# The experts' second biases: from a product on TensorE to eight steps on VectorE

## The chip, the cores and the metric

The program runs on all 8 cores of one Trainium2 chip, four to a die (cores 0 to 3, cores 4 to 7). Each core works alone on 2 of the 16 sequences, 128 tokens of 128 features; there is no exchange between cores. The metric is the device time of the slowest core. Before the change it is 88.29 us, the median of 3 runs (88.19 to 88.39).

## What is computed

Four attention blocks follow one another: self- and cross-attention with an MLP, cross-attention with an MLP, a top-10 token attention, and a last block with self-attention, cross-attention and a mixture of experts. The change lies in the mixture. Cut to that part, the reference is

```python
h = _ln(x, ln_g, ln_b)
logits = h @ rw.T + rb
vals, idx = jax.lax.top_k(logits, K)            # K = 2 of E = 8 experts
gates = jax.nn.softmax(vals, axis=-1)
h1 = gelu(einsum('nd,efd->enf', hf, fc1_w) + fc1_b[:, None, :])
eo = einsum('enf,edf->end', h1, fc2_w) + fc2_b[:, None, :]
mixed = (gathered * gates_f[..., None]).sum(axis=1)
return x + mixed
```

The kernel computes all 8 experts for all tokens, and gives those that were not chosen a gate of zero. So the result is `x + sum over e of gate_e * (h1_e @ W2_e) + sum over e of gate_e * b2_e`. The last sum is what the change moves.

## The kernel before

Every engine has one stream of instructions in the order of the code; engines wait for one another on semaphores. All weights are loaded by SyncE's queue at the start, in the order of their use (lines 277 to 294), the experts' last; five of these transfers count on the semaphore `moe`, and ScalarE, VectorE and TensorE wait for all five before the mixture.

The mixture is a pipeline over 8 experts, each with its hidden layer in four pieces of 128 (`CH` = 4):

- TensorE makes a hidden piece, `ps_s[:, c]` from `feat` and `moe1_sb` (line 1152). It alternates: the output product of expert e, piece c (line 1162, from `hid_e` and `moe2_sb`), then the hidden piece c of expert e + 1. Output sums lie in two banks by turns, `ps_q` for even experts and `ps_k` for odd ones. From expert 2 on it first waits for `mixed` to reach e - 1, as the bank must have been read.
- ScalarE applies Gelu to each hidden piece (line 549).
- VectorE mixes: line 782 for expert 0, line 784 for the others, `mix[e+1] = ps_e * gates[:, e] + mix[e]`. Ahead of that it computes the gates from the logits (lines 758 to 771).

The stream `x` is turned to tokens by partitions once, with the identity, into `ps_stream` (the bank `ps_u`, line 1146). That accumulation stays open. After the last piece of expert 2's round TensorE turns the gates (line 1169, 128 x 8 to 8 x 128 in `ps_x`), ScalarE copies them to `gates_t` (line 556), and after expert 4's round TensorE multiplies `gates_t` by the 8 x 128 tile of biases `moe_b2_sb` into the open sum (line 1172). Ahead of expert 6's mix VectorE adds `ps_stream` to the mix so far (line 778). The last mix (expert 7) is written out by SyncE (line 296).

An fp32 matmul appears in the trace as two matrix instructions ("x2" in a row of the chain). The trace writes `moe_sb` for `moe1_sb` and `moe2_sb`, and `moe_b_sb` for `moe_b2_sb`.

Of the kernel before, what the change touches and what calls it, by code (L numbers as in the profile page):

```python
# [10 lines left out]
ALU = mybir.AluOpType  # L11
# [6 lines left out]
P = 128  # L18
D = 128
# [13 lines left out]
EXPERTS = 8  # L33
# [73 lines left out]
def build(nc, x_in, ctx_in, weights, w2t_in, mlp_w, moe_w1, moe_w2, moe_b2, router_w, cols, moe_cols, early, late, out):  # L107
    with ExitStack() as ctx:
        def sb(name, shape, dt=F32):
            return ctx.enter_context(nc.sbuf_tensor(name, shape, dt))  # L110

        def sem(name):
            return ctx.enter_context(nc.semaphore(name))
# [3 lines left out]
        mlp_sb = sb("mlp_sb", [P, len(MLPS), 2, FF])  # L117
        moe1_sb = sb("moe1_sb", [P, EXPERTS, FF])
        moe2_sb = sb("moe2_sb", [P, EXPERTS, CH, D])
        moe_b2_sb = sb("moe_b2_sb", [EXPERTS, D])  # L120
        router_sb = sb("router_sb", [P, EXPERTS])
        cols_sb = sb("cols_sb", [P, len(COLS)])
        moe_cols_sb = sb("moe_cols_sb", [P, MOE_N])
# [2 lines left out]
        centre, ident, mean_of = sb("centre", [P, P]), sb("ident", [P, P]), sb("mean_of", [P, P])  # L126
# [13 lines left out]
        x_first, stream, stream_next = sb("x_first", [P, P]), sb("stream", [P, P]), sb("stream_next", [P, P])  # L140
# [30 lines left out]
        logits, rank8, gates = sb("logits", [P, EXPERTS]), sb("rank8", [P, EXPERTS]), sb("gates", [P, EXPERTS])  # L171
# [1 line left out]
        cmp_before = sb("cmp_before", [P, EXPERTS, EXPERTS])  # L173
        half_chosen, chosen_logits, tanh_e = sb("half_chosen", [P, EXPERTS]), sb("chosen_logits", [P, EXPERTS]), sb("tanh_e", [P, EXPERTS])
        middle, minus_middle = sb("middle", [P, 1]), sb("minus_middle", [P, 1])
        gates_t = sb("gates_t", [EXPERTS, P])
        mix = sb("mix", [P, EXPERTS + 1, D])

        ps_s = ctx.enter_context(nc.psum_tensor("ps_s", [P, BANKS, 512], F32))
        ps_x = ctx.enter_context(nc.psum_tensor("ps_x", [P, 512], F32))  # L180
# [3 lines left out]
        ps_centred, ps_stream, ps_variance = ps_x[:, 0:P], ps_u[:, 0:P], ps_k[:, 0:P]  # L184
# [41 lines left out]
        folds_act_copied = sem("folds_act_copied")  # L226

        logits_ready, middle_ready, tanh_ready, gates_ready = sem("logits_ready"), sem("middle_ready"), sem("tanh_ready"), sem("gates_ready")
        gates_turned, gates_copied, last_ready = sem("gates_turned"), sem("gates_copied"), sem("last_ready")
        expert_hidden, expert_active, expert_out, mixed = sem("expert_hidden"), sem("expert_active"), sem("expert_out"), sem("mixed")  # L230
        dve_chain, pool_chain, out_done = sem("dve_chain"), sem("pool_chain"), sem("out_done")

# [42 lines left out]
        @block.sync  # L275
        def _(sp):
            sp.dma_start(x_first[:, :], x_in).then_inc(x_loaded, 16)
            sp.dma_start(early_sb[:, :], early).then_inc(early_loaded, 16)
            sp.dma_start(ctx_sb[:, :], ctx_in).then_inc(ctx_loaded, 16)
            sp.dma_start(w_sb[:, 2:5, :], weights[:, 2:5, :]).then_inc(w_loaded["sa0"], 16)  # L280
            sp.dma_start(w_sb[:, 5:10, :], weights[:, 5:10, :]).then_inc(w_loaded["ca0"], 16)
            sp.dma_start(w2t_sb[:, :], w2t_in).then_inc(w_loaded["ff0"], 16)
            sp.dma_start(mlp_sb[:, 0], mlp_w[:, 0]).then_inc(w_loaded["ff0"], 16)
            sp.dma_start(w_sb[:, 10:14, :], weights[:, 10:14, :]).then_inc(w_loaded["ca1"], 16)
            sp.dma_start(mlp_sb[:, 1], mlp_w[:, 1]).then_inc(w_loaded["ff1"], 16)
            sp.dma_start(w_sb[:, 14:19, :], weights[:, 14:19, :]).then_inc(w_loaded["ca2"], 16)
            sp.dma_start(w_sb[:, 19:24, :], weights[:, 19:24, :]).then_inc(w_loaded["sa3"], 16)
            sp.dma_start(w_sb[:, 24:29, :], weights[:, 24:29, :]).then_inc(w_loaded["ca3"], 16)
            moe = w_loaded["moe"]
            sp.dma_start(moe_cols_sb[:, :], moe_cols).then_inc(moe, 16)  # L290
            sp.dma_start(router_sb[:, :], router_w).then_inc(moe, 16)
            sp.dma_start(moe_b2_sb[:, :], moe_b2).then_inc(moe, 16)
            sp.dma_start(moe1_sb[:, :, :], moe_w1).then_inc(moe, 16)
            sp.dma_start(moe2_sb[:, :, :, :], moe_w2).then_inc(moe, 16)
            sp.wait_ge(mixed, EXPERTS)
            sp.dma_start(out, mix[:, EXPERTS, :]).then_inc(out_done, 16)
            sp.wait_ge(out_done, 16)
# [101 lines left out]
        def _(act):  # L399
# [143 lines left out]
            for e in range(EXPERTS):  # L543
                if e >= 2:
                    act.wait_ge(expert_out, e - 1)
                for c in range(CH):
                    i = MOE_COLS.index((e, c))
                    act.wait_ge(expert_hidden, CH * e + c + 1)
                    nc.scalar.activation(hid_e[:, e % 2, c, :], ps_s[:, c, 0:P], ACT.Gelu,  # L549
                                         bias=moe_cols_sb[:, i:i + 1]).then_inc(expert_active, 1)  # L550
                if e == 1:
                    act.wait_ge(middle_ready, 1)
                    nc.scalar.activation(tanh_e[:, :], logits[:, :], ACT.Tanh, bias=minus_middle[:, :]).then_inc(tanh_ready, 1)
                if e == 3:
                    act.wait_ge(gates_turned, 1)
                    nc.scalar.copy(gates_t[:, :], ps_x[0:EXPERTS, P:2 * P]).then_inc(gates_copied, 1)


        @block.vector
        def _(dve):  # L560
            v = nc.vector
            chain = [0]

            def link(ins):

                chain[0] += 1
                ins.then_inc(dve_chain, 1)
                dve.wait_ge(dve_chain, chain[0])
# [205 lines left out]
            last = None  # L774
            for e in range(EXPERTS):
                if e == EXPERTS - 2:
                    dve.wait_ge(last_ready, 1)
                    link(v.tensor_tensor(mix[:, 0, :], ps_stream, last, ALU.add))
                    last = mix[:, 0, :]
                dve.wait_ge(expert_out, e + 1)  # L780
                if last is None:
                    v.tensor_scalar(mix[:, e + 1, :], ps_e[e % 2][:, 0:D], gates[:, e:e + 1], None, ALU.mult).then_inc(mixed, 1)
                else:
                    v.scalar_tensor_tensor(mix[:, e + 1, :], ps_e[e % 2][:, 0:D], gates[:, e:e + 1], last, ALU.mult, ALU.add).then_inc(mixed, 1)
                dve.wait_ge(mixed, e + 1)
                last = mix[:, e + 1, :]

# [2 lines left out]
        def _(pe):  # L790
            mm = nc.tensor.matmul
# [351 lines left out]
            variance("moe")  # L1143

            pe.wait_ge(stream_copied, len(JOINS))
            mm(ps_stream, stream[:, :], ident[:, :], start=True, stop=False)
            pe.wait_ge(w_loaded["moe"], 80)
            keep_warm(WARM_ROOT["moe"], ps_s[:, 3])
            pe.wait_ge(feat_ready, 4)
# [1 line left out]
            def expert_in(e, c):  # L1151
                mm(ps_s[:, c, 0:P], moe1_sb[:, e, c * P:(c + 1) * P], feat[:, :], start=True, stop=True).then_inc(expert_hidden, 1)  # L1152
# [4 lines left out]
            for e in range(EXPERTS):  # L1157
                if e >= 2:
                    pe.wait_ge(mixed, e - 1)
                for c in range(CH):  # L1160
                    pe.wait_ge(expert_active, CH * e + c + 1)
                    ins = mm(ps_e[e % 2][:, 0:D], hid_e[:, e % 2, c, :], moe2_sb[:, e, c, :], start=(c == 0), stop=(c == CH - 1))  # L1162
                    if c == CH - 1:
                        ins.then_inc(expert_out, 1)
                    if e + 1 < EXPERTS:
                        expert_in(e + 1, c)
                if e == 2:
                    pe.wait_ge(gates_ready, 1)
                    nc.tensor.transpose(ps_x[0:EXPERTS, P:2 * P], gates[:, :], ident[:, :]).then_inc(gates_turned, 1)
                if e == 4:  # L1170
                    pe.wait_ge(gates_copied, 1)
                    mm(ps_stream, gates_t[:, :], moe_b2_sb[:, :], start=False, stop=True).then_inc(last_ready, 1)


def shape_tables():
# [116 lines left out]
```

## Time and profile before

| | us |
|---|---|
| median of 3 runs | 88.29 (88.19 to 88.39) |
| the profiled execution | 88.94 |
| its span, slowest core (core 1) | 87.0 |
| spans of the 8 cores | 85.7 to 87.0 |
| TensorE busy in the span | 79.8 |
| ScalarE busy | 47.7 |
| VectorE busy | 43.5 |
| GpSimd busy | 20.9 |

The span runs from the first to the last instruction of a core; 1.9 us of the profiled execution lie outside it. The chain of work that ended last is followed back from the last instruction, at each step to what released it. A granted clock of 1.00 is TensorE's full 2.4 GHz. The mixture takes the last fifth of the span.

### The profile page before, as it was taken

The numbers are of one execution on the slowest core, as the hardware profiler recorded it, in microseconds if no ns is written. First come the engines' busy times: TensorE is split into PE (matmuls) and PEld (weight loads), VectorE is DVE, ScalarE is ACT, GpSimd is POOL, SyncE is SP. The second block draws the span as 40 slices with busy tenths as digits, with TensorE's granted clock in tenths as the row PEclk, the third lists the DMA queues.
The fourth block names the chain that finished last, engine by engine and source line by source line (L and its number), as shares of the span: only waits on it lengthen the run. The fifth ranks groups of instructions, "written<-read, shape, count | busy, mean of one in ns | idle before, by whom it ended". The sixth has DMA issues, their size and how long they took to land.

```text
span 87.0 us, 2468 instructions; the slowest of 8 cores (85.7 to 87.0 us)
## 1 busy us (share of the span) xinstructions
PE 79.8 (92%) x1001; PEld 62.5 (72%) x1001; DVE 43.5 (50%) x143; ACT 47.7 (55%) x144; POOL 20.9 (24%) x42
## 2 busy tenths in 40 slices
PE   5999899989987999989999889999999899999980
PEld 4659578756676976659667657765478799998970
DVE  2005697557665245670496569852961373111220
ACT  0524647623828761896865144612634988874650
POOL 3550632991007019007045620002000000000000
PEclk9999999999999999999999999999999999988899
DMA  1799899999999200000000000000000000000001
GB/s 26 152 234 288 223 308 362 269 316 354 316 320 331 117 8 0 0 8 0 0 0 0 8 0 0 0 0 8 0 8 0 0 0 0 0 0 8 0 0 30
DMA packets 2906, 8.03 MB, mean 92 GB/s; under 512 B 712, under 2 KB 1616, under 8 KB 2640
## 3 DMA queue, kind: packets, MB, share of 16 engines
q1 hardware_dynamic: 2464, 7.57, 27.8%
q10 hardware_dynamic: 432, 0.32, 1.8%
q8 instruction: 8, 0.13, 0.6%
q14 instruction: 2, 0.02, 0.1%
HBM read 7.82 MB, written 0.07 MB: 91 GB/s over the span
## 4 chain that ended last, share of the span: by engine, by line
PE 68%; DVE 18%; ACT 6%; issue 3%; POOL 2%; DVEq 0%; POOLq 0%
PE ps_s L1152 9%; PE ps_s L971 7%; PE ps_s L988 5%; PE ps_k L1162 5%; PE ps_s L795 5%; PE ps_q L1162 4%; DVE row_max L610 4%; PE ps_s L881 4%; PE ps_k L827 3%; DVE rden L634 3%; PE ps_x L813 2%; ACT shifted L446 2%; PE ps_k L819 2%; PE ps_x L804 2%; ACT root L414 2%
## 5 line engine op out<-in xcount | busy, mean ns | idle before, releaser
L549 ACT ACTIVATE hid_e<-ps_s,moe_cols_sb 128x128 f32<-128x128 f32 x32 | 11.4, 368 | 3.6 <-PE ps_s L1152 2.0
L1152 PE MATMUL ps_s<-feat,moe_sb 128*128 128x128 f32 x64 | 12.5, 286 | 0.3 <-DVE feat L594 0.3
L446 ACT ACTIVATE shifted<-ps_s,row_max 128x64 f32<-128x64 f32 x24 | 5.6, 315 | 9.5 <-DVE row_max L610 9.5
L610 DVE TENSOR_REDUCE row_max<-ps_s 128x4 f32<-128x256 f32 x24 | 9.0, 416 | 3.2 <-PE ps_s L881 3.2
L1152 PEld LDWEIGHTS ps_s<-feat,moe_sb 128*128 128x128 f32 x64 | 9.9, 201 | 0.6 <-DVE feat L594 0.6
L971 PE MATMUL ps_s<-ident,shifted 128*128 128x128 f32 x48 | 9.3, 297 | 0.5 <-ACT shifted L446 0.2
L454 ACT ACTIVATE probs_t<-ps_s 128x256 f32<-128x256 f32 x24 | 8.7, 386 | 1.8 <-PE ps_s L971 1.8
L405 ACT ACT_TABLE_LOAD x6 | 7.7, 1283 | 2.2 <-issue 2.1
L634 DVE RECIPROCAL rden<-ps_s 128x64 f32<-128x64 f32 x12 | 6.6, 558 | 3.6 <-PE ps_s L988 3.6
L881 PE MATMUL ps_s<-keys,queries 32*64 32x256 f32 x96 | 6.9, 386 | 1.1 <-ACT queries L527 0.4
L971 PEld LDWEIGHTS ps_s<-ident,shifted 128*128 128x128 f32 x48 | 5.0, 144 | 3.0 <-ACT shifted L446 1.1
L616 DVE TENSOR_TENSOR shifted<-ps_s,row_max 128x256 f32<-128x256 f32 x18 | 7.0, 415 | 0.0
L795 PE MATMUL ps_s<-zeros 128*32 128x256 bf16 x31 | 5.9, 344 | 0.9 <-POOL zeros L310 0.9
L418 ACT ACTIVATE squares<-ps_x 128x128 f32<-128x128 f32 x6 | 1.7, 278 | 9.1 <-PE ps_x L813 7.5
L1162 PE MATMUL ps_q<-moe_sb,hid_e 128*128 128x128 f32 x32 | 6.5, 288 | 0.0
L1162 PE MATMUL ps_k<-moe_sb,hid_e 128*128 128x128 f32 x32 | 6.1, 288 | 0.0
L881 PEld LDWEIGHTS ps_s<-keys,queries 32*64 32x64 f32 x96 | 3.2, 130 | 3.6 <-DVE queries L692 0.7
L331 POOL TENSOR_SCALAR stream_next<-stream,cols_sb 128x128 f32<-128x128 f32 x3 | 1.8, 605 | 15.5 <-DVE stream L574 15.5
L574 DVE TENSOR_TENSOR stream<-ps_u,stream_next 128x128 f32<-128x128 f32 x8 | 2.3, 289 | 6.0 <-PE ps_u L1103 2.3
L988 PE MATMUL ps_s<-probs_t,late_sb 128*32 128x64 f32 x192 | 5.1, 224 | 0.0
L1162 PEld LDWEIGHTS ps_q<-moe_sb,hid_e 128*128 128x128 f32 x32 | 5.1, 202 | 0.0
L1162 PEld LDWEIGHTS ps_k<-moe_sb,hid_e 128*128 128x128 f32 x32 | 4.9, 199 | 0.2
(227 smaller groups left out, 154.3 us busy)
## 6 DMA issues: line engine op xcount, KB each, us to landing
moe_sb<-in_moe_w SPq DMA_DIRECT2D x2, 2048.0 KB
w_sb<-in_weights SPq DMA_DIRECT2D x4, 320.0 KB, 9.7
mlp_sb<-in_mlp_w SPq DMA_DIRECT2D x2, 512.0 KB, 9.3
w2t_sb<-in_w2t SPq DMA_DIRECT2D x1, 256.0 KB, 6.4
w_sb<-in_weights SPq DMA_DIRECT2D x1, 256.0 KB, 9.0
w_sb<-in_weights SPq DMA_DIRECT2D x1, 192.0 KB, 5.0
late_sb<-in_late ACTq DMA_DIRECT2D x1, 152.0 KB, 4.5
w_sb<-in_weights ACTq DMA_DIRECT2D x1, 128.0 KB, 2.5
```

The source lines that it names most:

```text
L405: nc.scalar.preload_act_table_set(name)
L446: ins = nc.scalar.activation(shifted[:, ACT_BANK, keys_t], ps_s[:, ACT_BANK, keys_t], ACT.Identity, bias=row_max[:, ACT_BANK, t:t + 1])
L454: nc.scalar.activation(probs_t[:, b], both, ACT.Exp, scale=SCALE).then_inc(probs_ready, 1)
L549: nc.scalar.activation(hid_e[:, e % 2, c, :], ps_s[:, c, 0:P], ACT.Gelu, bias=moe_cols_sb[:, i:i + 1]).then_inc(expert_active, 1)
L610: v.tensor_reduce(row_max[:, b], scores[b % STRIPS], AX_X, ALU.max, negate=(b == ACT_BANK)).then_inc(row_max_ready, 1)
L634: v.reciprocal(rden[:, s], ps_s[:, s * STRIPS, 0:SEQ]).then_inc(den_inverted, 1)
L795: mm(bank[0:BLOCK_F, WARM_N:2 * WARM_N], zeros16[:, :].broadcast_to([P, BLOCK_F]), zeros16[:, :].broadcast_to([P, WARM_N]), start=True, st ...
L881: ins = mm(ps_s[h * SEQ:(h + 1) * SEQ, s * STRIPS + g, 0:SLOTS * SEQ], queries[r, s], keys[r, a, s].rearrange("p t k -> p (t k)"), start=n ...
L971: ins = nc.tensor.transpose(ps_s[:, b, at:at + HALVES * SEQ], shifted[:, b, j * BLOCK:(j + 1) * BLOCK], ident[:, :])
L988: ins = mm(ps_s[k * BLOCK_F:(k + 1) * BLOCK_F, s * STRIPS + (what is not None), 0:SEQ], cells[:, h * HALF_F:h * HALF_F + BLOCK_F], probs_t ...
L1152: mm(ps_s[:, c, 0:P], moe1_sb[:, e, c * P:(c + 1) * P], feat[:, :], start=True, stop=True).then_inc(expert_hidden, 1)
L1162: ins = mm(ps_e[e % 2][:, 0:D], hid_e[:, e % 2, c, :], moe2_sb[:, e, c, :], start=(c == 0), stop=(c == CH - 1))
```

## The change

The biases are laid out in memory for all 128 partitions (4 KB become 512 KB) and their transfer goes behind those of the experts' weights. The gates are no longer turned, copied and multiplied. In their place VectorE adds, two after each mix of the experts 1 to 4, `gated_b[i] = moe_b2_sb[i] * gates[:, i] + so far`, beginning with the turned stream in `ps_stream`. Ahead of expert 6's mix it adds the eighth of these sums to the mix. The identity product of the stream closes its accumulation and signals `stream_turned`.

```diff
-        moe_b2_sb = sb("moe_b2_sb", [EXPERTS, D])
+        moe_b2_sb = sb("moe_b2_sb", [P, EXPERTS, D])
...
-            sp.dma_start(moe_b2_sb[:, :], moe_b2).then_inc(moe, 16)
             sp.dma_start(moe1_sb[:, :, :], moe_w1).then_inc(moe, 16)
             sp.dma_start(moe2_sb[:, :, :, :], moe_w2).then_inc(moe, 16)
+            sp.dma_start(moe_b2_sb[:, :, :], moe_b2).then_inc(moe, 16)
...
-                if e == 3:
-                    act.wait_ge(gates_turned, 1)
-                    nc.scalar.copy(gates_t[:, :], ps_x[0:EXPERTS, P:2 * P]).then_inc(gates_copied, 1)
...
                 if e == EXPERTS - 2:
-                    dve.wait_ge(last_ready, 1)
-                    link(v.tensor_tensor(mix[:, 0, :], ps_stream, last, ALU.add))
+                    dve.wait_ge(bias_gated, EXPERTS)
+                    link(v.tensor_tensor(mix[:, 0, :], gated_b[:, EXPERTS - 1, :], last, ALU.add))
...
+                if 1 <= e < 5:
+
+                    for i in (2 * e - 2, 2 * e - 1):
+                        if i == 0:
+                            dve.wait_ge(stream_turned, 1)
+                            so_far = ps_stream
+                        else:
+                            dve.wait_ge(bias_gated, i)
+                            so_far = gated_b[:, i - 1, :]
+                        v.scalar_tensor_tensor(gated_b[:, i, :], moe_b2_sb[:, i, :], gates[:, i:i + 1], so_far, ALU.mult, ALU.add).then_inc(bias_gated, 1)
...
-            mm(ps_stream, stream[:, :], ident[:, :], start=True, stop=False)
+            mm(ps_stream, stream[:, :], ident[:, :], start=True, stop=True).then_inc(stream_turned, 1)
...
-                if e == 2:
-                    pe.wait_ge(gates_ready, 1)
-                    nc.tensor.transpose(ps_x[0:EXPERTS, P:2 * P], gates[:, :], ident[:, :]).then_inc(gates_turned, 1)
-                if e == 4:
-                    pe.wait_ge(gates_copied, 1)
-                    mm(ps_stream, gates_t[:, :], moe_b2_sb[:, :], start=False, stop=True).then_inc(last_ready, 1)
...
-        "moe_b2": a["L3_xattn_e_fc2_b"],
+        "moe_b2": np.broadcast_to(a["L3_xattn_e_fc2_b"][None], (P, EXPERTS, D)),
```

On TensorE, between the last output product of expert 4 (`ps_q`) and the second of expert 5 (`ps_k`), the order before was:

```order
L1162 MATMUL ps_q<-moe2_sb,hid_e 128x128 [waits expert_active]
L1152 MATMUL ps_s<-feat,moe1_sb 128x128
L1172 MATMUL ps_u<-moe_b2_sb,gates_t 128x128 [waits gates_copied]
L1162 MATMUL ps_k<-moe2_sb,hid_e 128x128 [waits expert_active,mixed]
L1152 MATMUL ps_s<-feat,moe1_sb 128x128
```

The same place after the change, where line 1162 has become 1169 and line 1152 has become 1159:

```order
L1169 MATMUL ps_q<-moe2_sb,hid_e 128x128 [waits expert_active]
L1159 MATMUL ps_s<-feat,moe1_sb 128x128
L1169 MATMUL ps_k<-moe2_sb,hid_e 128x128 [waits expert_active,mixed]
L1159 MATMUL ps_s<-feat,moe1_sb 128x128
L1169 MATMUL ps_k<-moe2_sb,hid_e 128x128 [waits expert_active]
```

The product of the gates and the biases is gone, and nothing has taken its place; the same holds for the turning of the gates two experts earlier.

On VectorE, from the gates to expert 3's mix, the order before was:

```order
L771 SCALAR_TENSOR_TENSOR gates<-tanh_e,half_chosen 128x8 [waits tanh_ready]
L782 TENSOR_SCALAR mix<-ps_q,gates 128x128 [waits expert_out,gates_ready]
L784 SCALAR_TENSOR_TENSOR mix<-ps_k,gates,mix 128x128 [waits expert_out,mixed]
L784 SCALAR_TENSOR_TENSOR mix<-ps_q,gates,mix 128x128 [waits expert_out,mixed]
L784 SCALAR_TENSOR_TENSOR mix<-ps_k,gates,mix 128x128 [waits expert_out,mixed]
```

The same stretch after the change (line 771 has become 768, 782 has become 779, 784 has become 781, and line 791 is the gated bias):

```order
L768 SCALAR_TENSOR_TENSOR gates<-tanh_e,half_chosen 128x8 [waits tanh_ready]
L779 TENSOR_SCALAR mix<-ps_q,gates 128x128 [waits expert_out,gates_ready]
L781 SCALAR_TENSOR_TENSOR mix<-ps_k,gates,mix 128x128 [waits expert_out,mixed]
L791 SCALAR_TENSOR_TENSOR gated_b<-moe_b2_sb,gates,ps_u 128x128 [waits stream_turned]
L791 SCALAR_TENSOR_TENSOR gated_b<-moe_b2_sb,gates,gated_b 128x128 [waits bias_gated]
L781 SCALAR_TENSOR_TENSOR mix<-ps_q,gates,mix 128x128 [waits expert_out,mixed]
L791 SCALAR_TENSOR_TENSOR gated_b<-moe_b2_sb,gates,gated_b 128x128 [waits bias_gated] x2
L781 SCALAR_TENSOR_TENSOR mix<-ps_k,gates,mix 128x128 [waits expert_out,mixed]
```

Each mix of the experts 1 to 4 now has two gated biases behind it, each of which waits for the one ahead of it; the first also reads the turned stream from the bank `ps_u`.

On SyncE's queue the last loads stood in this order before:

```order
L290 DMA moe_cols_sb<-in_moe_cols 128x40
L291 DMA router_sb<-in_router_w 128x8
L292 DMA moe_b2_sb<-in_moe_b2 8x128
L293 DMA moe1_sb<-in_moe_w1 128x4096
L294 DMA moe2_sb<-in_moe_w2 128x4096
```

And after the change:

```order
L290 DMA moe_cols_sb<-in_moe_cols 128x40
L291 DMA router_sb<-in_router_w 128x8
L292 DMA moe1_sb<-in_moe_w1 128x4096
L293 DMA moe2_sb<-in_moe_w2 128x4096
L294 DMA moe_b2_sb<-in_moe_b2 128x1024
```

The bias transfer is the last load of the program now, and 128 times as large.

## Rows read from the trace of the kernel before

**Rows 1.** The page: span, busy time of engines, chain's shares by engine.
```profile
span 87.0 us, 2468 instructions; the slowest of 8 cores (85.7 to 87.0 us)
PE 79.8 (92%) x1001; PEld 62.5 (72%) x1001; DVE 43.5 (50%) x143; ACT 47.7 (55%) x144; POOL 20.9 (24%) x42
...
PE 68%; DVE 18%; ACT 6%; issue 3%; POOL 2%; DVEq 0%; POOLq 0%
```

**Rows 2.** Chain that ended last, core 1, mixture: start us, length us, what.
```profile
68.15 1.16 PE ps_s L1152 x8
...
74.67 0.22 PE ps_s L1152 x2
75.00 0.22 PE ps_k L1162 x2
...
78.61 0.27 PE ps_s L1152 x2
78.88 0.48 PE ps_u L1172 x2
79.36 0.48 PE ps_k L1162 x2
...
84.67 0.35 DVE mix L784
```

**Rows 3.** Spans and granted clock of cores 1 and 4.
```profile
core 1: 87.0 us, clock 0.988
...
core 4: 85.7 us, clock 1.000
```

**Rows 4.** The same chain on core 4, around the product.
```profile
77.89 0.22 PE ps_s L1152 x2
78.11 0.41 PE ps_u L1172 x2
78.52 0.42 PE ps_k L1162 x2
78.94 0.22 PE ps_s L1152 x2
```

**Rows 5.** Windows, core 1: length, busy by engine, PEclk, DMA share, GB/s.
```profile
76.00:78.00 2.00, 2.00 (x19) 2.00 (x18) 0.35 (x1) 1.55 (x5) 0.00 (x0) 0.90 0.00 0
78.00:80.00 2.00, 2.00 (x14) 1.71 (x13) 0.35 (x1) 0.95 (x3) 0.00 (x0) 0.81 0.04 8
80.00:82.00 2.00, 2.00 (x17) 2.00 (x17) 0.42 (x2) 1.36 (x4) 0.00 (x0) 0.81 0.00 0
82.00:84.00 2.00, 2.00 (x19) 2.00 (x19) 0.57 (x2) 1.56 (x5) 0.00 (x0) 0.97 0.00 0
```

**Rows 6.** Timeline, core 1, VectorE and TensorE: start, length, engine, line, what, idle before.
```profile
73.00 0.35 DVE L784 SCALAR_TENSOR_TENSOR mix<-ps_k,gates,mix 128x128 f32<-128x128 f32 x1 [0.50 <-PE ps_k L1162]
...
74.79 0.35 DVE L784 SCALAR_TENSOR_TENSOR mix<-ps_q,gates,mix 128x128 f32<-128x128 f32 x1 [1.44 <-PE ps_q L1162]
...
76.62 0.39 PE L1162 MATMUL ps_q<-moe_sb,hid_e 128*128 128x128 f32 x2
...
81.55 0.35 DVE L784 SCALAR_TENSOR_TENSOR mix<-ps_k,gates,mix 128x128 f32<-128x128 f32 x1 [2.48 <-PE ps_k L1162]
...
81.93 0.29 DVE L778 TENSOR_TENSOR mix<-ps_u,mix 128x128 f32<-128x128 f32 x1
```

**Rows 7.** Line 592, a three-operand step from SBUF alone; GpSimd beside its first.
```profile
L592 DVE SCALAR_TENSOR_TENSOR feat_a<-centred_sb,cols_sb,root x2: 347/570/794, 27.1 to 52.0; 128x128 f32<-128x128 f32 x2
...
26.72 1.04 POOL L341 TENSOR_TENSOR keys<-keys_raw,early_sb 128x512 f32<-128x512 f32 x1
```

**Rows 8.** Timeline, core 1, ScalarE: the copy of the gates; Gelu on the page.
```profile
75.20 0.24 ACT L556 COPY gates_t<-ps_x 8x128 f32<-8x128 f32 x1
...
L549 ACT ACTIVATE hid_e<-ps_s,moe_cols_sb 128x128 f32<-128x128 f32 x32 | 11.4, 368 | 3.6 <-PE ps_s L1152 2.0
```

**Rows 9.** The page: transfer rate over the span in 40 slices.
```profile
GB/s 26 152 234 288 223 308 362 269 316 354 316 320 331 117 8 0 0 8 0 0 0 0 8 0 0 0 0 8 0 8 0 0 0 0 0 0 8 0 0 30
```

More of the change, by code:

```diff
@@ L175, in build @@
         middle, minus_middle = sb("middle", [P, 1]), sb("minus_middle", [P, 1])
-        gates_t = sb("gates_t", [EXPERTS, P])
+        gated_b = sb("gated_b", [P, EXPERTS, D])
         mix = sb("mix", [P, EXPERTS + 1, D])
@@ L228, in build @@
         logits_ready, middle_ready, tanh_ready, gates_ready = sem("logits_ready"), sem("middle_ready"), sem("tanh_ready"), sem("gates_ready")
-        gates_turned, gates_copied, last_ready = sem("gates_turned"), sem("gates_copied"), sem("last_ready")
+        stream_turned, bias_gated = sem("stream_turned"), sem("bias_gated")
         expert_hidden, expert_active, expert_out, mixed = sem("expert_hidden"), sem("expert_active"), sem("expert_out"), sem("mixed")
```

## The prediction

> **What bounds the kernel now.** I read the page first: TensorE is busy for 79.8 of 87.0 us and holds 68% of the chain that ended last [rows 1]. Then I followed that chain into the mixture of experts. There it is TensorE alone, without a gap, from the first hidden piece at 68.15 until the last mix at 84.67 [rows 2]. A step on TensorE in this stretch therefore moves the end by its full length, and a step on another engine moves it only if it makes TensorE wait.
>
> The pieces of the chain give the price of a normal step: one matmul takes 0.22 us at the full 2.4 GHz, and 0.27 us on core 1 in the stretch where the granted clock is 0.81 [rows 2]. The windows show that stretch: 0.90 in 76 to 78 us, 0.81 until 82, 0.97 after [rows 5]. On core 4 the clock is 1.000 throughout and the span 1.3 us shorter [rows 3]. So the slowest core carries a low-clock stretch, and the removed product lies in the middle of it.
>
> **What is removed from TensorE.** The turning of the gates: the hidden piece that starts at 74.67 ends at 74.89, and the next piece starts at 75.00 [rows 2], so the turning costs 0.11 us.
>
> The product of gates and biases: on core 1 its piece is 0.48 us long, and the expert product behind it also takes 0.48 where its neighbours take 0.27 [rows 2]. The price is 0.48 + (0.48 - 0.27) = 0.69 us. On core 4, at full clock, it is 0.41 + (0.42 - 0.22) = 0.61 us [rows 4]. The shape is the same kind of stream as the others (128 columns, two matrix instructions); only the eight rows are different, so I read the excess as the price of going to eight rows and back. Without the product the expert products follow one another as everywhere else. The bounds are 0.22 (only its own slot comes back, see the rivals) and 0.69; I take the measured 0.61 to 0.69, because both cores show the excess on the product and on the step right behind it.
>
> The Trainium skill, "TensorE: Matmul & The Clock Gate", section "Why this matters for your kernels", says that one matmul with a short contraction takes the time of a full one; by that the product would be worth one normal slot. The Trainium skill, "TensorEngine Tiling", section "Tiling Modes", says that changing the tiling mode (not just the tile) drains the engine. The trace sides with the second: 0.41 and 0.42 in a row where 0.22 is normal [rows 4].
>
> Together: 0.11 + 0.69 = 0.80 us on core 1, 0.11 + 0.61 = 0.72 us on a core at full clock. One correction: if the low clock ends at the same moment and not at the same place of the program, the 0.80 us pulled forward are 0.80 / 0.27 = 3 pieces that now run at 0.27 in place of 0.22, which gives 0.13 back, so 0.67. The gain is between 0.67 and 0.80; I take 0.74, the middle, which is also next to the full-clock value.
>
> **What is removed from ScalarE.** The copy of the gates, 0.24 us [rows 8]. It is not on the chain and is counted as nothing. Could ScalarE be late next? Four Gelus of 0.368 us are 1.47 us for an expert [rows 8], eight TensorE pieces of 0.22 are 1.78. It stays 0.31 us an expert ahead, so TensorE remains the bound.
>
> **What is added to VectorE.** Eight gated biases. The nearest row is line 592, the same three-operand step with both tensors in SBUF: 0.347 at best and 0.794 at worst [rows 7]. The worst one ran at 27.1 us, beside a GpSimd step from 26.72 to 27.76 [rows 7]; in the windows of the mixture GpSimd is at 0.00 [rows 5]. So I take 0.35, and with the hand-over 0.38 from start to start (81.55 to 81.93 for a mix and the step behind it) [rows 6].
>
> The Trainium skill, "SBUF — State Buffer", section "Who interferes with whom", warns of just this step: with two SBUF inputs VectorE contends with a GpSimd instruction that reads SBUF, and one blocks until the other is done. The trace agrees (0.794 against 0.347) and shows no such neighbour where the new steps stand.
>
> A round is 1.79 us, from the mix at 73.00 to the mix at 74.79 [rows 6]. One mix and two biases are 3 x 0.38 = 1.14, so each round keeps 0.65 idle. Queued behind a bias, which waits for the one ahead of it, is the next mix, and for that TensorE waits: expert 4's first product starts at 76.62 and needs expert 2's mix, done at 74.79 + 0.35 = 75.14 [rows 6]. So TensorE has 1.48 us of cover beyond VectorE's own idle time. With 0.794 for every bias a round is 0.38 + 2 x 0.83 = 2.04, 0.25 too long, after four rounds 1.0 us late, and still inside 1.48. Both ends cost nothing. With the cover gone each further microsecond would count in full. The addition ahead of expert 6 reads SBUF in place of the bank and keeps its place; it took 0.29 [rows 6], its product comes a round later, and it costs nothing.
>
> **What is added to the transfers.** The biases become 128 x 8 x 128 x 4 bytes, 512 KB, the last load of SyncE's queue. The full slices move 223 to 362 GB/s, so it takes 1.4 to 2.3 us; the loads fade in the 14th slice of 2.175 us, at about 30 us [rows 9], so the end moves to about 32 us. The mixture needs it at 68 us. Nothing stands behind it in the queue but the output, which waits for the last mix. The cost is nothing, and it would take a delay of over 30 us to change that.
>
> **The sum.** The profiled execution took 88.94 us, 0.65 above the median of 88.29. 88.94 - 0.74 = 88.20 for an execution like the profiled one, and 88.29 - 0.74 = 87.55 us for the median.
>
> **Rivals.**
> - *Only one slot comes back.* The excess around the product could belong to that place of the program, not to the product: 78 to 80 us is the one of the four windows with a transfer, 8 GB/s [rows 5]. Then the gain is 0.11 + 0.22 = 0.33, 87.96 us. Against it: single 8 GB/s slices stand at five other places without loads [rows 9], and core 4 shows the same excess to 0.01 us on two adjacent steps [rows 4].
> - *The low clock lasts to the end.* If on the first die the clock stays at 0.81 because the pause of the product is gone, the pieces between 82.3 (0.97 in the last window is 0.3 us of low clock) and the last mix, some 2.3 us or 10 pieces, cost 0.05 more each, 0.5 us. The gain shrinks to 0.30, 87.99 us. For it: the clock rose some 3 us after that product [rows 2, 5]. Against it: nothing shows that the product made it rise.
> - *The low clock begins earlier, and the kernel gets slower.* The price is 0.05 us a piece. Slower by over 0.18 us needs (0.74 + 0.18) / 0.05 = 18 more low pieces, so a fall about 4 us earlier, near 73 us. If it fell at 68.15 already, 40 pieces would cost 2.0 us: 89.55 us. For it: one die has such a stretch and the other has none [rows 3]. Against it: ahead of 74.67 TensorE's work is unchanged.
> - *VectorE falls behind.* To make the kernel slower a round would have to be (1.48 + 0.92) / 4 = 0.60 too long, a bias step of 1.0 us; the worst row is 0.794.
> - *It does nothing*: the end is set by something that the chain doesn't show. The chain of two cores speaks against it.
>
> **How the numbers follow.** Forecast 0.73 (87.45 to 87.65); one slot only 0.08; low clock to the end 0.08; earlier low clock 0.05; VectorE behind 0.02; nothing 0.04. Two tenths of a per cent, 0.18 us, is about what a measurement of this kernel tells from no change. The first three are faster: 0.89; same 0.04; slower 0.07. The range goes up to 88.05 to take in the two smaller gains at 87.96 and 87.99, and down to 87.3, the full 0.80 from the fastest run (88.19), less 0.1.
>
> **What would show it.** Right: in the chain of the changed kernel TensorE's pieces are 0.22 or 0.27 through the whole mixture, with no 0.4 among them; every core's span is 0.65 to 0.8 us shorter; the gated biases take about 0.35 each, and each mix still waits for TensorE. Wrong: a 0.4 us piece at the same place though the product is gone; a TensorE wait for a mix; biases of over 0.8 us; a granted clock that is low for clearly more than 5.5 us.

## The result, and the profile after

The changed kernel takes 87.76 us (median of 4 runs, 87.59 to 87.79) against 88.34 for the kernel before (4 runs, 88.19 to 88.42; three of them are those of the table ahead of the prediction). The ratio is 0.9933, with an interval of 0.9914 to 0.9952: 0.58 us less, between 0.42 and 0.76. A second comparison gave 0.9929 (0.9898 to 0.9960). The forecast was 87.55 us in a range of 87.3 to 88.05, so the sign and the range held and the forecast lies 0.21 us below. Medians and ratios here and below leave out runs over 1.5% above the fastest of the same kernel, of which the kernel before had three beside the later experiments.

The page of the changed kernel, in the lines that answer to [rows 1, 9], and from its list of transfers the biases' own (KB, and us from issue to landing):

```profile
span 85.6 us, 2469 instructions; the slowest of 8 cores (84.5 to 85.6 us)
...
PE 78.3 (91%) x998; PEld 61.2 (71%) x998; DVE 45.9 (54%) x151; ACT 47.6 (56%) x143; POOL 21.0 (24%) x42
...
GB/s 28 155 238 234 173 270 405 407 309 321 321 337 341 268 119 0 0 8 0 0 0 0 8 0 0 0 8 0 0 0 8 0 0 0 0 0 0 8 0 34
...
PE 68%; DVE 18%; ACT 6%; issue 3%; POOL 2%; DVEq 0%; POOLq 0%
...
moe_b_sb<-in_moe_b SPq DMA_DIRECT2D x1, 512.0 KB, 21.0
```

TensorE has three matrix instructions fewer, VectorE eight instructions more, and the shares of the chain are the same. The last loads now fill the 15th slice (119 GB/s, was 8), which ends at 15 x 2.14 = 32 us, 36 us before the mixture.

The reading that carries most is the length of the mixture on one core, from the start of the first hidden piece to the start of the last mix, because the start of that stage wanders by over 1 us from core to core (67.19 to 68.32 within this execution) and the total time follows the core that ends last. The chain of the changed kernel, on core 4 (start us, length us, what):

```profile
68.28 1.16 PE ps_s L1159 x8
...
74.80 0.22 PE ps_s L1159 x2
75.03 0.22 PE ps_k L1169 x2
...
78.38 0.22 PE ps_s L1159 x2
78.60 0.22 PE ps_k L1169 x2
...
82.17 0.96 PE ps_k L1169 x8
...
83.23 0.35 DVE mix L781
```

And of the kernel before, the two ends of the same stretch on core 4, which ran it at full clock:

```profile
67.69 1.16 PE ps_s L1152 x8
...
83.34 0.35 DVE mix L784
```

Where the turning stood, the pieces now follow each other without the 0.11 us gap; where 0.41 and 0.42 stood in a row [rows 4], every piece is 0.22. The mixture is 83.23 - 68.28 = 14.95 us, where it was 83.34 - 67.69 = 15.65: 0.70 less in these rounded rows, and 0.72 was the prediction's sum for a core at full clock. All eight cores of the changed kernel show 14.94 or 14.95, and the four cores of the kernel before that ran at full clock 15.65 or 15.66.

What was added, in the timeline of VectorE (start, length, engine, line, what; in brackets idle time before and who ended it):

```profile
73.13 0.35 DVE L781 SCALAR_TENSOR_TENSOR mix<-ps_k,gates,mix 128x128 f32<-128x128 f32 x1 [0.50 <-PE ps_k L1169]
73.40 0.34 DVE L791 SCALAR_TENSOR_TENSOR gated_b<-moe_b_sb,gates,ps_u 128x128 f32<-128x128 f32 x1
73.78 0.35 DVE L791 SCALAR_TENSOR_TENSOR gated_b<-moe_b_sb,gates,gated_b 128x128 f32<-128x128 f32 x1
74.91 0.35 DVE L781 SCALAR_TENSOR_TENSOR mix<-ps_q,gates,mix 128x128 f32<-128x128 f32 x1 [0.78 <-PE ps_q L1169]
...
80.27 0.35 DVE L781 SCALAR_TENSOR_TENSOR mix<-ps_k,gates,mix 128x128 f32<-128x128 f32 x1 [0.79 <-PE ps_k L1169]
80.66 0.29 DVE L775 TENSOR_TENSOR mix<-gated_b,mix 128x128 f32<-128x128 f32 x1
```

The gated biases take 0.34 and 0.35 us, and VectorE still idles 0.78 or 0.79 us in each round, waiting for TensorE. Note the starts: the first bias begins 0.27 us behind its mix, the next 0.38 behind the first. The first does not wait for the mix, the second waits for the first. So a mix with two biases occupies 0.27 + 0.38 + 0.35 = 1.00 us, not the 1.14 of the prediction.

### The profile page after: what moved, and what is told of

Its sections match the earlier page's. It is cut to its first block, busy times and chain, and to the rows that moved or that the text cites. A ratio compares the mean times of both kernels' runs of the same rounds, so it can differ in the third digit from the quotient of the medians.

```text
span 85.6 us, 2469 instructions; the slowest of 8 cores (84.5 to 85.6 us)
## 1 busy us (share of the span) xinstructions
PE 78.3 (91%) x998; PEld 61.2 (71%) x998; DVE 45.9 (54%) x151; ACT 47.6 (56%) x143; POOL 21.0 (24%) x42
## 4 chain that ended last, share of the span: by engine, by line
PE 68%; DVE 18%; ACT 6%; issue 3%; POOL 2%; DVEq 0%; POOLq 0%
PE ps_s L1159 9%; PE ps_s L978 7%; PE ps_s L995 5%; PE ps_s L802 5%; PE ps_q L1169 4%; PE ps_k L1169 4%; DVE row_max L607 4%; PE ps_s L888 4%; PE ps_k L834 4%; DVE rden L631 3%; PE ps_x L820 2%; ACT shifted L446 2%; PE ps_k L826 2%; PE ps_x L811 2%; ACT root L414 2%
## 5 line engine op out<-in xcount | busy, mean ns | idle before, releaser
L1159 PE MATMUL ps_s<-feat,moe_sb 128*128 128x128 f32 x64 | 12.0, 277 | 0.3 <-DVE feat L591 0.3
L802 PEld LDWEIGHTS ps_s<-zeros 128*32 128x32 bf16 x31 | 3.3, 118 | 2.5 <-POOL zeros L310 0.9
L995 PE MATMUL ps_s<-probs_t,values 128*32 128x64 f32 x192 | 4.9, 220 | 0.0
```

Of the source, the lines that this page charges most:

```text
L802: mm(bank[0:BLOCK_F, WARM_N:2 * WARM_N], zeros16[:, :].broadcast_to([P, BLOCK_F]), zeros16[:, :].broadcast_to([P, WARM_N]), start=True, st ...
L995: ins = mm(ps_s[k * BLOCK_F:(k + 1) * BLOCK_F, s * STRIPS + (what is not None), 0:SEQ], cells[:, h * HALF_F:h * HALF_F + BLOCK_F], probs_t ...
```

## The experiments

The theory was that the gain is TensorE's path work alone, 0.11 + 0.61 us, that 0.39 of it is the price of going to eight rows and back, and that VectorE's steps are free within a cover of about 1.5 us, which is how late a mix may end before TensorE has to wait for it. The rivals were that the excess at the product belongs to its place in the program or to its wait for the gates; that the added work on VectorE and the larger transfer eat a part of the gain; and that a neighbour on GpSimd would leave it free as well.

The first four ran together, beside 19 runs of the kernel before (median 88.37 us, every core's granted clock 0.998 or more).

**The changed kernel again.** No edit.

> The changed kernel once more, beside the three below. Theory (the eight-row product pays for changing the shape of the array, 0.61 us at full clock, the turning 0.11, all that was added is hidden): 0.72 us faster than the kernel before on cores at full clock. Rival (something that was added costs 0.1 to 0.2 us, which is why the first measurement showed 0.58 and not 0.74): 0.5 to 0.6 us faster, and slower than the kernel without any bias by the same 0.1 to 0.2 us.

Measured: 87.72 us (8 runs), the second ratio given above.

**Without the product alone.** The kernel before, in which the turned stream closes its bank by itself; the turning and the copy stay.

```diff
-            mm(ps_stream, stream[:, :], ident[:, :], start=True, stop=False)
+            mm(ps_stream, stream[:, :], ident[:, :], start=True, stop=True).then_inc(last_ready, 1)
...
-                if e == 4:
-                    pe.wait_ge(gates_copied, 1)
-                    mm(ps_stream, gates_t[:, :], moe_b2_sb[:, :], start=False, stop=True).then_inc(last_ready, 1)
```

> The kernel before without the product of gates and biases (the sum of the gated biases is left out); the turning and the copy stay, VectorE's steps are those of before. Theory: 0.61 us faster at full clock, and a chain without the two 0.41 us pieces, the 0.11 us of the turning still in it. Rival (the excess belongs to the place of the program): 0.22 us faster, and a step of about 0.4 us still at that place.

Measured: 87.76 us (6 runs), ratio 0.9926 (0.9898 to 0.9954). The chain on core 1, with the turning between its neighbours:

```profile
68.95 1.16 PE ps_s L1152 x8
...
75.47 0.22 PE ps_s L1152 x2
75.69 0.11 PE ps_x L1169
75.80 0.22 PE ps_k L1162 x2
...
84.00 0.35 DVE mix L784
```

The mixture is 15.05 us. The product alone is worth 15.65 - 15.05 = 0.60, and what is left over the changed kernel, 0.10 to 0.11, is the turning, which the row shows at 0.11. ScalarE's copy is still in this kernel, and with the turning at its full length nothing is left for it to cost. The turning's weights have eight columns, and the piece behind it has the normal 0.22: no excess comes with few columns.

**Without any second bias.** The kernel before with turning, copy and product all gone, and nothing in their place.

```diff
-                if e == 3:
-                    act.wait_ge(gates_turned, 1)
-                    nc.scalar.copy(gates_t[:, :], ps_x[0:EXPERTS, P:2 * P]).then_inc(gates_copied, 1)
...
-                if e == 2:
-                    pe.wait_ge(gates_ready, 1)
-                    nc.tensor.transpose(ps_x[0:EXPERTS, P:2 * P], gates[:, :], ident[:, :]).then_inc(gates_turned, 1)
-                if e == 4:
-                    pe.wait_ge(gates_copied, 1)
-                    mm(ps_stream, gates_t[:, :], moe_b2_sb[:, :], start=False, stop=True).then_inc(last_ready, 1)
```

> The kernel before without turning, copy and product (the sum of the gated biases is left out), and without what the change adds. Theory: 0.72 us faster than before, the same as the changed kernel within 0.1 us. Rival (VectorE's steps or the 512 KB cost something): 0.1 to 0.2 us faster than the changed kernel.

Measured: 87.63 us (6 runs), ratio 0.9892 (0.9862 to 0.9923). The ends of the mixture on its core 0:

```profile
68.48 1.16 PE ps_s L1149 x8
...
83.42 0.35 DVE mix L781
```

That is 14.94 us, as in the changed kernel. So in this stage the eight steps on VectorE and the 512 KB cost 0.00. For the rest of the program the times are less sharp: this kernel is ahead of the changed one by 0.09 us in the medians, 0.03 in the mean of all cores' spans and 0.33 by the ratios, whose intervals overlap. They show no price outside the mixture, and don't exclude a small one.

**The product on 128 rows.** The kernel before, with gates and biases padded by zero rows, so that the same product has the shape of its neighbours.

```diff
-        moe_b2_sb = sb("moe_b2_sb", [EXPERTS, D])
+        moe_b2_sb = sb("moe_b2_sb", [P, D])
...
-        gates_t = sb("gates_t", [EXPERTS, P])
+        gates_t = sb("gates_t", [P, P])
...
-                    nc.scalar.copy(gates_t[:, :], ps_x[0:EXPERTS, P:2 * P]).then_inc(gates_copied, 1)
+                    act.wait_ge(gates_cleared, 1)
+                    nc.scalar.copy(gates_t[0:EXPERTS, :], ps_x[0:EXPERTS, P:2 * P]).then_inc(gates_copied, 1)
```

> The kernel before with the product made over 128 rows (gates and biases padded with zeros); it still takes a matmul of its own. Theory (the price is that of eight rows): the product takes one normal piece of 0.22 us and the step behind it too, 0.39 us faster than before. Rival (the excess belongs to the place, or to the wait on the copied gates): two pieces of 0.41 us as before, no gain.

Measured: 88.12 us (12 runs), ratio 0.9964 (0.9945 to 0.9983). The chain on core 6:

```profile
68.24 1.16 PE ps_s L1154 x8
...
78.44 0.22 PE ps_s L1154 x2
78.67 0.22 PE ps_u L1174 x2
78.89 0.22 PE ps_k L1164 x2
...
83.52 0.35 DVE mix L786
```

Same place, same wait for the copied gates, same open sum in the bank, and the excess is gone: 0.22 and 0.22 where [rows 4] has 0.41 and 0.42. The mixture is 15.28, that is 0.34 = 0.11 + 0.22 above the changed kernel. The rival of the place and the rival of the wait fall here.

**An eight-row product put into the changed kernel, once and twice.** It stands where the gates' product stood in the kernel before, reads weights that have long been there, writes a part of a bank that nobody reads, and waits for nothing. `range(1)` is one, `range(2)` two.

```diff
+                if e == 4:
+                    for _ in range(1):
+                        mm(ps_x[:, 2 * P:3 * P], moe1_sb[0:EXPERTS, 0, 0:P], moe2_sb[0:EXPERTS, 0, 0, :], start=True, stop=True)
```

> The changed kernel with one product of eight rows set back at the place of the old one (after expert 4's round), from weights already there into an unused bank, waiting for nothing. Theory (the change of the array's shape costs, not the wait for the gates nor the open sum): a piece of 0.41 us and one of 0.42 behind it at full clock, 0.61 us on the mixture. Rival (the old product was late for its wait or its bank): one piece of 0.22 us.

> The same with two products of eight rows, one behind the other. Theory (the price is paid for going to eight rows and once for going back): the second product costs a normal slot, 0.22 us or less, so 0.8 us in all. Rival (every product of eight rows pays it): 0.41 for the second too, 1.0 to 1.2 us in all.

Measured in a single run each: 88.47 and 88.82 us, beside a median of 88.39 of the kernel before (13 runs). The chain with one of them, on core 2:

```profile
68.51 1.16 PE ps_s L1159 x8
...
78.83 0.41 PE ps_x L1176 x2
79.24 0.42 PE ps_k L1169 x2
...
84.06 0.35 DVE mix L781
```

And with two, on core 4:

```profile
68.78 1.16 PE ps_s L1159 x8
...
79.09 0.64 PE ps_x L1176 x4
79.73 0.42 PE ps_k L1169 x2
...
84.55 0.35 DVE mix L781
```

One brings back 15.55 - 14.95 = 0.60 us, with the 0.41 and 0.42 of the kernel before. The second adds 15.77 - 15.55 = 0.22, one normal slot. So the excess is paid once for the way to eight rows (0.19) and once for the way back (0.20), not for each product. The weight loads of the kernel with one product, on core 2, show where the time goes (PEld is TensorE's weight load):

```profile
78.33 0.30 PEld L1159 LDWEIGHTS ps_s<-feat,moe_sb 128*128 128x128 f32 x2
...
78.76 0.29 PEld L1176 LDWEIGHTS ps_x<-moe_sb 8*128 8x128 f32 x2
...
79.17 0.30 PEld L1169 LDWEIGHTS ps_k<-moe_sb,hid_e 128*128 128x128 f32 x2
```

Between full products a load starts every 0.22 us, 0.11 ahead of its own matmul (78.33 and 78.44), so that it is hidden under the piece before. The load of the eight rows starts 0.43 us after the one ahead of it, the load behind it 0.41, and both start together with their matmul (78.76 and 79.17): on the way in and on the way out nothing is loaded ahead. The Trainium skill, "TensorEngine Tiling (Array Packing)", section "Tiling Modes", says that changing the tiling mode, not just the tile, drains the engine. For the rows the trace agrees: two products of one shape share a single 0.39, and at both changes the load is held back. The turning, whose weights are narrow in columns, shows no such price. Only eight rows against 128 were run, so what other numbers of rows cost stays open.

**Three and four spare steps on VectorE in each round.** They read the biases and write a buffer that nobody reads, in the changed kernel; `range(3)` makes five steps behind a mix, `range(4)` six.

```diff
+                    for k in range(3):
+                        link(v.scalar_tensor_tensor(spare[:, :], moe_b2_sb[:, k, :], gates[:, k:k + 1], moe_b2_sb[:, k + 1, :], ALU.mult, ALU.add))
```

> The changed kernel with three more steps of the same form behind each pair of gated biases (their result is not used). Theory: 0.38 from start to start makes a round 6 x 0.38 = 2.28 us against 1.79; after four rounds expert 5's mix is 1.97 late, 0.49 more than the cover of 1.48, so TensorE waits about 0.4 to 0.5 us ahead of expert 7's first product and the kernel is that much slower than the changed one. Rival (VectorE is hidden whatever it does here): no difference.

> The changed kernel with four more steps of the same form behind each pair of gated biases (their result is not used). With three more a round took 2.07 us and expert 5's mix came 1.14 late, inside the cover. One more step of 0.38 makes a round 2.45 us, 0.66 too long; after four rounds the mix is 2.64 late. Theory (TensorE has 1.48 us of cover): TensorE waits and the mixture is about 1.1 to 1.3 us longer than the changed kernel's 14.94. Rival (VectorE alone is always hidden, and GpSimd's steps slowed something else): 14.94 as before.

Measured: with five 87.73 us (10 runs), ratio 0.9924 (0.9894 to 0.9954), no different from the changed kernel; with six, in a single run, 89.25 us beside 88.42 for one of the kernel before. From VectorE's timeline with five, experts 2 and 5, and the chain's ends:

```profile
75.33 0.35 DVE L782 SCALAR_TENSOR_TENSOR mix<-ps_q,gates,mix 128x128 f32<-128x128 f32 x1
...
81.54 0.35 DVE L782 SCALAR_TENSOR_TENSOR mix<-ps_k,gates,mix 128x128 f32<-128x128 f32 x1
```
```profile
68.41 1.16 PE ps_s L1162 x8
...
83.36 0.35 DVE mix L782
```

With six, the chain, and TensorE's waits (total us, times, longest):

```profile
68.57 1.16 PE ps_s L1162 x8
...
83.33 0.36 DVE mix L782
83.74 1.17 PE ps_k L1172 x8
85.00 0.35 DVE mix L782
```
```profile
PEld ps_q L1172 <- DVE mix L782: 0.7, 1, 0.7
PEld ps_k L1172 <- DVE mix L782: 0.6, 1, 0.6
```

With five the mixes no longer wait for TensorE and come (81.54 - 75.33) / 3 = 2.07 us apart; expert 5's mix starts 1.14 us later than in the changed kernel, counted from expert 1's, and the mixture is still 14.95. The price that was expected here did not come, because it was worked out with 0.38 us from start to start for all six steps of a round (2.28); at the two places where a step doesn't wait for the one ahead, from the mix to the first bias and from the second bias to the first spare step, it is 0.27, and 2.28 - 2 x 0.11 = 2.06. With six, expert 5's mix is 2.77 us late, TensorE waits, the chain turns to VectorE, and the mixture is 16.43: 1.48 us longer. So 2.77 - 1.48 = 1.29 us of lateness were free. The prediction's cover of 1.48 us was 0.2 too large, and the rows show what it left out. In the changed kernel expert 7's eight matrix instructions begin at 82.17, 1.55 us after expert 5's mix is done (80.27 + 0.35), and add 0.96 us to a stream that is running. Behind a wait they begin 0.05 us after the mix (83.33 + 0.36 to 83.74) and take 1.17: 1.55 - 0.05 - 0.21 = 1.29.

**A neighbour on GpSimd.** In the changed kernel GpSimd multiplies two parts of a weight, from the gates on, eight times, and so reads SBUF all through VectorE's new steps; in a second kernel it writes constants there instead, sixteen times.

```diff
+            pool.wait_ge(w_loaded["moe"], 80)
+            pool.wait_ge(gates_ready, 1)
+            for _ in range(8):
+                link(pool.tensor_tensor(beside[:, :], moe1_sb[:, 0, :], moe1_sb[:, 1, :], ALU.mult))
```
```diff
+            for _ in range(16):
+                link(pool.memset(beside[:, :], 1.0))
```

> The changed kernel with eight GpSimd steps (128 x 512, two SBUF inputs, about 1.04 us each) from the moment the gates are ready; they write an unused tile. Theory: beside them the gated biases with two SBUF inputs take 0.35 to about 0.8 us, the mixes, which read a bank, stay at 0.35; the cover of 1.48 us takes it up, TensorE's pieces keep their times and the kernel is as fast as the changed one within 0.15 us. Rival (VectorE's delay reaches TensorE): waits of TensorE for a mix and 0.3 us or more.

> The kernel with GpSimd beside the mixture, with sixteen GpSimd fills of 128 x 512 in place of the eight steps that read two inputs: GpSimd only writes. Theory (a gated bias waits for GpSimd because both read, as the Trainium skill, page SBUF — State Buffer, section Who interferes with whom, has it): gated biases at 0.35 us, mixture 14.94 us. Rival (any GpSimd step blocks VectorE's step with two SBUF inputs): biases of 0.7 us or more, and a longer mixture if they pass 0.8.

Measured with the reading neighbour: 89.11 us (7 runs), ratio 1.0082 (1.0058 to 1.0107), slower than the kernel before. From its groups of instructions (line, engine, operation, out<-in, shape, count | busy us, mean ns | idle):

```profile
L400 POOL TENSOR_TENSOR beside<-moe_sb 128x512 f32<-128x512 f32 x8 | 10.2, 1270 | 13.4 <-DVE gates L773 12.8
L796 DVE SCALAR_TENSOR_TENSOR gated_b<-moe_b_sb,gates,gated_b 128x128 f32<-128x128 f32 x7 | 8.8, 1260 | 0.1
L786 DVE SCALAR_TENSOR_TENSOR mix<-ps_k,gates,mix 128x128 f32<-128x128 f32 x4 | 1.4, 344 | 1.1 <-PE ps_k L1174 1.1
L796 DVE SCALAR_TENSOR_TENSOR gated_b<-moe_b_sb,gates,ps_u 128x128 f32<-128x128 f32 x1 | 0.3, 340 | 0.0
```

And of the kernel with the writing neighbour:

```profile
L400 POOL MEMSET beside<- 128x512 f32 x16 | 8.4, 525 | 13.6 <-DVE gates L773 12.8
L796 DVE SCALAR_TENSOR_TENSOR gated_b<-moe_b_sb,gates,gated_b 128x128 f32<-128x128 f32 x7 | 2.4, 348 | 0.1
```

The seven biases with both tensors in SBUF go from 0.35 to 1.26 us each, as long as one GpSimd step; the eighth, which has one input from a bank, and the mixes, which have one too, stay at 0.34. Beside the writing neighbour the seven keep 0.348, and the mixture is 14.94 on every core (its time, 88.31 us in a single run, comes from a late start of the mixture on one core, 69.24 against 67.49 to 68.18). The Trainium skill, "SBUF — State Buffer", section "Who interferes with whom", has this rule: a VectorE instruction with two SBUF inputs contends with a GpSimd instruction that reads SBUF, not with one that only writes it. Both runs agree. Step by step, on core 0, each of the seven starts while a GpSimd step runs and ends 0.15 us behind that step's end, as the one at 76.62 does: 76.62 + 1.31 = 77.93, beside a GpSimd step that ends at 76.51 + 1.27 = 77.78. GpSimd isn't slowed: its first step, with none of the seven beside it, takes 1.27 as well. In the reading run a round is 2.70 us, expert 5's mix is 2.90 us late, and the mixture is 1.60 longer, which gives the cover again: 1.30.

## Why the prediction was right, and where it was not

- **TensorE without a gap as the bound.** It held: each step taken out of its stream moved the end of the mixture by its full length (0.11, 0.60, 0.71), and none of the steps added elsewhere did until TensorE waited.
- **The product at 0.61 to 0.69.** The full-clock value held (0.60 from the run without the product alone, 0.60 from putting one back), and so did its split into one slot of 0.22 and 0.39 for the change of shape. The rival *only one slot comes back* is refuted by the changed kernel and by the product on 128 rows.
- **The turning at 0.11.** Held, 0.10 to 0.11.
- **The sum of 0.74.** This term was slightly over-sized: 0.70 to 0.72 was measured in the mixture, and the sum to take was the 0.72 of a core at full clock. 0.74 is the middle of 0.67 and 0.80, two sums for the stretch at a granted clock of 0.81 that [rows 3, 5] show on one die. That stretch belongs to the profiled execution, where on core 1 it alone accounts for (84.67 - 68.15) - 15.65 = 0.87 us [rows 2]; the 19 runs of the kernel before in the second comparison show 0.998 or more on every core. That the middle of two sums for a low clock falls 0.02 from the sum at full clock is luck. (0.67 is also misworked: 3 pieces at 0.05 are 0.15, not 0.13, and give 0.65.) Both rivals of the low clock ask for a stretch that is not there: all eight cores of the changed kernel have 1.000 in its profiled execution, and no core of its 12 runs is under 0.996. A trace with such a value, core 0 of the run without any second bias (0.997), has a clock under 1.00 only from 84 to 86 us, where TensorE has no work left, and its mixture is 14.94.
- **The time of 87.55.** 88.34 - 0.72 would be 87.62, and 87.76 was measured. The mean over all cores' spans in the second comparison fell by 0.68 us for the changed kernel and 0.71 without any second bias, next to the mixture's 0.70 and 0.71. The rest, 0.14 us of the first comparison, lies inside its interval (0.42 to 0.76 of gain); no run shows a cause for it, and with a start of the mixture that wanders by 1 us the runs can't tell it from chance.
- **VectorE's steps at nothing.** Right in the result: 14.94 to 14.95 with them and without any of them. Two sizes in the step were wrong. The 0.38 from start to start holds only where a step waits for the one ahead; else it is 0.27, so a round takes 1.00 us and not 1.14. And the cover is 1.29 us and not 1.48.
- **"Both ends cost nothing".** This bound failed. I took the worst row of the trace, 0.794, for the worst that a GpSimd neighbour can do [rows 7]; but that row was no worst case, it was a wait for the rest of a GpSimd step: it ended at 27.11 + 0.79 = 27.90, 0.14 us behind the GpSimd step's end at 27.76, as the seven biases do. A neighbour that reads throughout makes it 1.26, past the break-even of 1.0 us that the rival of VectorE named, and that kernel was slower than the kernel before. The forecast was saved by the row that shows GpSimd at 0.00 in the mixture [rows 5], not by the bound.
- **ScalarE's copy and the 512 KB at nothing.** Held: the loads ended at about 32 us as worked out, the mixture without the 512 KB is as long, and the run that keeps the copy is longer by the turning alone.
- **What would show it.** The chain has no piece of 0.4 left, biases take 0.35, each mix waits for TensorE, as written. Of the cores at full clock before, the spans fell from 85.7, 85.7, 86.3 and 85.8 to 85.6, 85.5, 84.5 and 85.6, not each by the 0.65 to 0.8 that was written: the span carries the start's wandering, the mixture doesn't.

## What to carry to other kernels

A small product in the midst of full ones is priced from the trace with the step behind it: here a slot of 0.22 us cost 0.61 because the shape changed and changed back, and either padding it to the neighbours' shape (0.37 back) or giving it to an engine with idle time (all of it) recovers that. Work moved to an idle engine is free while its lateness stays inside the cover of the bound engine; measure that cover by adding spare steps, and remember that a stream that has been stopped costs something to start again. Price a stage by its own length on each core: the same 0.7 us stood out to 0.02 there, while the total needed many runs to tell 0.4 from 0.8.

## What the runs showed of the hardware

- Eight rows between full products on TensorE cost 0.19 us on the way in and 0.20 on the way out, for these fp32 pieces of 128 columns; at both changes the weight load starts 0.41 to 0.43 us behind the one ahead of it, where 0.22 is normal; few columns in the weights cost nothing extra.
- A VectorE step with two SBUF inputs that starts while a GpSimd step reads SBUF ends 0.15 us behind that step (seven of seven, 1.16 to 1.38 us in place of 0.35, beside steps of 1.27); with one input from a bank, or beside a GpSimd step that only writes, it takes 0.34 to 0.35.
- Two steps of 0.35 us on VectorE start 0.27 us apart when the second does not wait for the first, and 0.38 apart when it does.
